# Full-height taps product in the warm-up, state output in four quarters, state inputs and the end of layer 2 in 64-column pairs

### Which function is being tuned?

```python
h = concat(edge(x), txt)                         # 333 tokens x 256
m = depthwise_conv3(layernorm(layernorm(h)))     # along the tokens
u = tanh(m @ Wi + bi)
x_state, decay = tanh(m @ Wsin + bsin), sigmoid(m @ Wd + bd)     # 64 features each
state_t = decay_t * state_(t-1) + (1 - decay_t) * x_state_t
y = sigmoid(m @ Wsel + bsel) * states @ Wso + bso                # 64 -> 256
g = sigmoid(m @ Wg + bg)
h = h + layernorm(h) + (g * y + (1 - g) * u) @ Wout + bout
z = layernorm(h)
h = h + s2 * (relu(s1 * (relu(s0 * [z, -z] @ K0) * 2) @ K1) * 2) @ K2
```

### What does the change do?

The taps product takes all 128 rows of `rows_one`, of which 127 are zeros (`ones` is 128 x 128 too), with a memset on VectorE ahead of the load, and one 64-column product of zeros is put before it. The state inputs become pairs of 64 output columns. In the steps where the mixer follows the first quarter of layer 2 (the second quarter in the first step), the last products of that quarter become such pairs. The state output becomes four products of 64 rows and 64 columns, and its waits stand before the second half of the last g product.

```diff
         row_at, row_width = spans(ROW_PARTS)
         col_at, col_width = spans(COL_PARTS)
         w_at, w_width = spans(W_PARTS)
-        rows_one = sb("rows_one", [1, 18])
-        ones = sb("ones", [1, P])
+        rows_one = sb("rows_one", [P, 18])
+        ones = sb("ones", [P, P])
         calm = sb("calm", [P, P])
         rows_all = sb("rows_all", [P, row_width])
         minus_one = sb("minus_one", [P, 1])
...
         pow2 = sig("pow2", 1, start=-1)
 
         pe_t1 = sig("pe_t1", NF)
-        pe_sd = sig("pe_sd", 3)
+        pe_sd = sig("pe_sd", 4)
         pe_u = sig("pe_u", 2 * NF)
         pe_g = sig("pe_g", 2 * NF)
-        pe_so = sig("pe_so", NF)
+        pe_so = sig("pe_so", 2 * NF)
         pe_out = sig("pe_out", NT)
         pe_t2 = sig("pe_t2", NF)
         pe_f1 = sig("pe_f1", NPAIR)
-        pe_f2 = sig("pe_f2", NPAIR)
+        pe_f2 = sig("pe_f2", NPAIR, 2)
         pe_f3 = sig("pe_f3", 2)
         pe_text = sig("pe_text", 1)
         text_lo = sig("text_lo", 1)
...
                 load_text(b + 2)
                 store(b)
 
-            sp.dma_start(rows_one[:], row_pack[0:18].unsqueeze(0)).then_inc(ld_row, 16)
+            sp.wait_ge(rows_clear, 1)
+            sp.dma_start(rows_one[0:1], row_pack[0:18].unsqueeze(0)).then_inc(ld_row, 16)
             for c, j in ((0, 0), (0, 1), (1, 1), (2, 1)):
                 sp.dma_start(img[:, 0, c, j], x[0, c, j * P:(j + 1) * P]).then_inc(ld_block[c][j], 16)
             sp.sem_inc(st_out.sem, st_out.start)
...
                        scale=mix_scale[:, f, 1:2], bias=mid_bias[:, f:f + 1]).then_inc(mid_ok.sem, 1)
 
             def gate_state(n):
-                wait(act, pe_sd, n, 1)
+                wait(act, pe_sd, n, 2)
                 act_fn(dec[:], Bk[SD:P, 0, 0:S], ACT.Sigmoid, bias=col_bd).then_inc(gates.sem, 1)
                 act_fn(xs[:], Bk[0:SD, 0, 0:S], ACT.Tanh, bias=col_bsin).then_inc(gates.sem, 1)
                 for half, (lo, hi) in enumerate(SEL_TOKENS):
-                    wait(act, pe_sd, n, 2 + half)
+                    wait(act, pe_sd, n, 3 + half)
                     rows = slice(half * SD, (half + 1) * SD)
                     act_fn(sel[:, lo:hi], Bk[rows, 1, 0:hi - lo], ACT.Sigmoid, bias=col_bsel[rows]).then_inc(gates.sem, 1)
 
...
                 rows = P if t < 2 else TXT
                 wait(dve, ln1, n, NT + 10)
                 if t == 1:
-                    wait(dve, pe_so, n, NF)
+                    wait(dve, pe_so, n, 2 * NF)
                 else:
                     wait(dve, g_ok, n, NF)
                 V.scalar_tensor_tensor(LATER_OUT[t][0:rows], h0[0:rows, t], rs1p[0:rows, t:t + 1], row_bout[0:rows],
...
                 for f in range(NF):
                     if f and n_later:
                         seed_residual(n, 1)
-                    wait(dve, pe_so, n, f + 1)
+                    wait(dve, pe_so, n, 2 * (f + 1))
                     wait(dve, u_ok, n, f + 1)
                     V.scalar_tensor_tensor(yu[:, f], A[:, f, 0:S], col_bso[:, f:f + 1], uT[:, f],
                                            ALU.add, ALU.subtract).then_inc(yz.sem, 1)
...
                     residual_bias(t, par)
 
 
+            V.memset(rows_one[:], 0.0).then_inc(rows_clear, 1)
             dve.sem_inc(fin.sem, fin.start)
             dve.wait_ge(rows_psum, 1)
             V.tensor_scalar(taps[:], Bk[:, 0, 0:18], 0.5, None, ALU.mult).then_inc(taps_set, 1)
...
             def project_part(dst, w, f, k):
                 return mm(dst, w[:, k, f * P:(f + 1) * P], mixT[:, k], start=(k == 0), stop=(k == NF - 1))
 
-            def project(dst, w, f, done):
+            def project(dst, w, f, done, last_wait=None):
 
                 for k in range(NF):
+                    if last_wait and k == NF - 1:
+                        last_wait()
                     for half in range(2):
                         lo = f * P + half * SD
                         last = mm(dst[half * SD:(half + 1) * SD], w[:, k, lo:lo + SD], mixT[:, k],
...
                 for k in range(NF):
                     wait(pe, mix, n, k + 1)
-                    last = mm(Bk[:, 0, 0:S], w_sd[:, k], mixT[:, k], start=(k == 0), stop=(k == NF - 1))
-                last.then_inc(pe_sd.sem, 1)
+                    for half in range(2):
+                        rows = slice(half * SD, (half + 1) * SD)
+                        sd = mm(Bk[rows, 0, 0:S], w_sd[:, k, rows], mixT[:, k], start=(k == 0), stop=(k == NF - 1))
+                        if k == NF - 1:
+                            sd.then_inc(pe_sd.sem, 1)
                 for k in range(NF):
                     for half, (lo, hi) in enumerate(SEL_TOKENS):
                         sel_mm = mm(Bk[half * SD:(half + 1) * SD, 1, 0:hi - lo], w_sel[:, k], mixT[:, k, lo:hi],
...
                 project_part(Bk[:, 0, 0:S], w_sd, 0, 0)
                 project_part(A[:, 0, 0:S], w_i, 0, 0)
                 wait(pe, mix, 0, 2)
-                project_part(Bk[:, 0, 0:S], w_sd, 0, 1).then_inc(pe_sd.sem, 1)
+                project_part(Bk[:, 0, 0:S], w_sd, 0, 1).then_inc(pe_sd.sem, 2)
                 for k in range(NF):
                     for half, (lo, hi) in enumerate(SEL_TOKENS):
                         sel_mm = mm(Bk[half * SD:(half + 1) * SD, 1, 0:hi - lo], w_sel[:, k], mixT[:, k, lo:hi],
...
                 for f in features:
                     project(Bk[:, f, 0:S], w_g, f, pe_g.sem)
 
+            def state_ready(n):
+                wait(pe, u_ok, n, NF)
+                wait(pe, state, n, 2 + NF)
+
+            def state_output_quarters(n):
+
+                for f in range(NF):
+                    rows = slice(f * SD, (f + 1) * SD)
+                    for half in range(2):
+                        cut = slice(half * SD, (half + 1) * SD)
+                        mm(A[cut, f, 0:S], w_so[rows, cut], selst[rows], start=True, stop=True).then_inc(pe_so.sem, 1)
+
             def state_output(n):
                 wait(pe, u_ok, n, NF)
                 for f in range(NF):
                     half = slice(f * SD, (f + 1) * SD)
                     wait(pe, state, n, 3 + f)
-                    mm(A[:, f, 0:S], w_so[half], selst[half], start=True, stop=True).then_inc(pe_so.sem, 1)
+                    mm(A[:, f, 0:S], w_so[half], selst[half], start=True, stop=True).then_inc(pe_so.sem, 2)
 
             def mixer_output(n):
 
...
                                     k == 0, k == NF - 1)
                 last.then_inc(pe_f1.sem, 1)
 
-            def layer2(n, q):
+            def layer2(n, q, paired_end=False):
                 if q == 0:
                     wait(pe, r0l_ok, n, 2)
                 if q >= 2:
...
                                 pe.wait_ge(w_ready[1], k + 1)
                                 if k % 2 == 0:
                                     wait(pe, r0l_ok, n, k // 2 + 1)
-                            last = both(LAYER2[q][:, m, 0:S], w1[:, k, lo:lo + P], k, r0h, r0l,
-                                        k == 0, k == NH - 1)
-                last.then_inc(pe_f2.sem, 1)
+                            if paired_end and m == 1 and k == NH - 1:
+                                for part in (r0h, r0l):
+                                    for half in range(2):
+                                        last = mm(LAYER2[q][half * SD:(half + 1) * SD, m, 0:S],
+                                                  w1[:, k, lo + half * SD:lo + (half + 1) * SD], part[:, k, 0:S],
+                                                  start=False, stop=(part is r0l))
+                                        if part is r0l:
+                                            last.then_inc(pe_f2.sem, 1)
+                            else:
+                                last = both(LAYER2[q][:, m, 0:S], w1[:, k, lo:lo + P], k, r0h, r0l,
+                                            k == 0, k == NH - 1)
+                if not paired_end:
+                    last.then_inc(pe_f2.sem, 2)
 
             def layer3(n, tiles, ks):
 
...
             def gated_inputs(n):
                 state_inputs(n)
                 u_inputs(n)
-                g_inputs(n)
-                state_output(n)
+                g_inputs(n, (0,))
+                project(Bk[:, 1, 0:S], w_g, 1, pe_g.sem, lambda: state_ready(n))
+                state_output_quarters(n)
 
             def step(b, mixer=True, first=False):
                 n = b + 1
...
                 if mixer and not first:
                     transposes(norm, norm_ok, n, pe_t1)
                 layer1(b, NPAIR - 1)
-                layer2(b, 0)
+                layer2(b, 0, mixer and not first)
                 if first:
                     transposes(norm, norm_ok, n, pe_t1)
                 elif mixer:
                     gated_inputs(n)
-                layer2(b, 1)
+                layer2(b, 1, first)
                 if first:
                     gated_inputs(n)
                 elif mixer:
...
             pe.wait_ge(calm_set, 1)
             keep_busy(Q[1], 2)
```

(2 more changed lines are left out.)

### Where does the old version spend its time?

The page is one execution under the profiler, slowest core; times in us unless marked ns, Lnnn a source line. Parts: engine busy times, 40 slices in busy tenths (PEclk is TensorE's granted clock), DMA queues, the critical chain, the costliest instruction groups (busy, mean ns, idle before and its releaser), DMA issues.

```text
span 334.7 us, 6289 instructions
## 1 busy us (share of the span) xinstructions
PE 329.9 (99%) x2342; PEld 232.6 (69%) x2342; DVE 259.9 (78%) x571; ACT 163.7 (49%) x295; POOL 30.0 (9%) x49
## 2 busy tenths in 40 slices
PE   8999999999999999999999999999999999999996
PEld 7866565787577766787577865787566865777665
DVE  5798989889997799888997899887997766526122
ACT  4498856277424762357515663258514644234110
POOL 5301200110000100110001100101001100100000
PEclk9999999999999999999999999999999999999999
DMA  6950040003200122002300122001200000001001
GB/s 205 324 139 0 1 134 25 12 8 97 96 9 0 45 91 78 1 3 78 120 9 0 41 64 93 9 0 41 65 9 2 26 17 0 3 0 43 0 2 41
DMA packets 15661, 16.16 MB, mean 48 GB/s; under 512 B 2375, under 2 KB 13859, under 8 KB 15639
## 3 DMA queue, kind: packets, MB, share of 16 engines
q1 hardware_dynamic: 15257, 15.52, 14.7%
q10 hardware_dynamic: 382, 0.34, 0.3%
HBM read 9.96 MB, written 2.73 MB: 38 GB/s over the span
## 4 chain that ended last, share of the span: by engine, by line
PE 96%; DVE 2%; ACT 1%; issue 0%; POOL 0%; ACTq 0%; DVEq 0%; POOLq 0%
PE psQ L1322 25%; PE psQ L1323 24%; PE psQ L1381 7%; PE psB L1248 5%; PE psA L1248 5%; PE psB L1315 4%; PE psQ L1331 3%; PE psA L1208 3%; PE psQ L1235 2%; PE psB L1257 2%; PE psQ L1392 2%; PE psA L1305 2%; PE psA L1315 2%; PE psB L1261 1%; PE psB L1322 1%; PE psB L1323 1%
## 5 line engine op out<-in xcount | busy, mean ns | idle before, releaser
L1322 PE MATMUL psQ<-r0h,w 128*128 128x333 f16 x512 | 145.8, 304 | 0.1
L1323 PE MATMUL psQ<-r0l,w 128*128 128x333 f16 x512 | 145.7, 304 | 0.0
L760 DVE SCALAR_TENSOR_TENSOR edge<-gray,taps,edge 128x512 f32<-128x512 f32 x96 | 67.1, 746 | 1.5 <-ACT edge L478 1.3
L1322 PEld LDWEIGHTS psQ<-r0h,w 128*128 128x128 f16 x512 | 49.5, 97 | 26.4 <-issue 3.7
L1323 PEld LDWEIGHTS psQ<-r0l,w 128*128 128x128 f16 x512 | 49.5, 97 | 23.2
L550 ACT ACTIVATE r<-psQ 128x666 f16<-128x666 f32 x32 | 23.2, 726 | 81.3 <-PE psQ L1323 81.3
L977 DVE SCALAR_TENSOR_TENSOR r<-psQ,r 128x666 f16<-128x666 f32 x32 | 27.2, 851 | 30.7 <-ACT r L550 30.7
L977 DVE SCALAR_TENSOR_TENSOR r0l<-psQ,r0h 128x666 f16<-128x666 f32 x24 | 20.4, 851 | 8.7 <-ACT r0h L550 8.7
L1381 PE MATMUL psQ<-w,r 128*128 128x256 f16 x224 | 26.7, 273 | 0.0
L445 POOL TENSOR_TENSOR rs<-var,neg_half 128x3 f32<-128x3 f32 x7 | 8.6, 1234 | 181.7 <-DVE var L951 181.7
L1381 PEld LDWEIGHTS psQ<-w,r 128*128 128x128 f16 x224 | 21.6, 97 | 2.9
(11 more groups left out here) (177 smaller groups left out, 501.9 us busy)
## 6 DMA issues: line engine op xcount, KB each, us to landing
img<-in_x_dram SPq DMA_DIRECT2D x7, 768.0 KB, 4.8
gray<-gray SPq DMA_DIRECT2D x12, 225.8 KB
out_dram<-outb SPq DMA_DIRECT2D x7, 256.0 KB
k_raw<-in_L_ffn_k_dram SPq DMA_DIRECT2D x1, 1024.0 KB, 6.4
w_in<-in_w_pack_dram SPq DMA_DIRECT2D x1, 704.0 KB, 7.8
h<-in_txt_dram SPq DMA_DIRECT2D x8, 77.0 KB
out_dram<-outb SPq DMA_DIRECT2D x7, 77.0 KB
img<-in_x_dram SPq DMA_DIRECT2D x4, 128.0 KB, 2.7
```

The lines of the kernel that those rows point to most:

```text
L760: V.scalar_tensor_tensor(edge[c][:], gray[:, par, dy, :, dx:dx + D], taps[:, tap:tap + 1], edge[c][:], ALU.mult, ALU.add).then_inc(edge_ac ...
L1322: mm(dst, lhs, high[:, k, 0:S], start=first, stop=False)
L1323: return mm(dst, lhs, low[:, k, 0:S], start=False, stop=last)
```

### What were the times without the change?

| | before |
|---|---|
| median of 3 runs | 336.54 us (335.99 to 336.81) |
| profiled execution, its own time | 336.52 us |
| its span | 334.7 us |
| TensorE matmul busy | 329.9 us, 99% |
| VectorE busy | 259.9 us, 78% |
| ScalarE busy | 163.7 us, 49% |
| granted TensorE clock | 1.0 |
| TensorE's part of the chain that ended last | 96% |

### What happened to the run time?

The edit hardly moved the run time (+0.19%).

| | before | changed |
|---|---|---|
| median of 20 runs | 336.48 us | 336.98 us |
| ratio, 95% interval | | 1.0019 (1.0013 to 1.0026) |
| profiled execution's span | 334.7 us | 335.4 us |

The account below looks back on a forecast made before the run. The prediction took TensorE to bound the kernel, with 96% of the chain that ended last. From 336.5 us it took 1.4 for seven mixer blocks and 0.3 for the warm-up, giving 334.8 us, range 333.2 to 336.2.

Parts of the forecast that it names:

- Both terms of the sum: The two savings subtracted from 336.5 us: 1.4 us over seven mixer blocks and 0.3 us in the warm-up.
- The later taps cost at most 0.3 us, and the warm-up gains 0.3 us in the likeliest case: In the warm-up at the start: 0.3 us gained, between 0.3 lost and 1.2 gained.
- the sign: Whole kernel: faster by over 0.3% with chance 0.68, within 0.3% 0.27, slower 0.05.
- Everything on VectorE follows those taps: In the warm-up: the tap load now waits for a memset, and all VectorE work comes after the taps; no separate size.
- A taps product without a pause may bring the clock's rise forward: In the warm-up: a full taps product may end the 634 ns convolution products, 378 ns once the clock is up, before 7 us.
- 0.2 us a block, 1.4 us over seven: Mixer blocks: state inputs save 0.05 to 0.1 us, state output 0.15, end of layer 2 zero to 0.05.
- The end of layer 2: In the mixer blocks: pairing keeps the entry count per column and moves the shape change to f16, gaining zero to 0.05 us.
- The state output was to give 0.15 us: In a mixer block: four quarters together need one row stream, near 0.58 us instead of 0.76, and the idle weight load shrinks.
- The earlier wait should not stall: Before the last g products: selected states are ready a microsecond before the state output, so the moved wait costs nothing.
- The strongest counter-case: Whole kernel: shape changes cost as before, one added at 0.1 us a block, start 0.3 us later, giving 337.5 us.

### Why the prediction missed

The main cause of the outcome is a later start. The change lets the load of the 18 taps wait for a memset; the load then lands behind image packets, the taps product starts 0.70 us later (2.15 to 2.85 us), and all further work of TensorE at the start stands behind it. The wait and its memset, put into the kernel before without the rest of the change, made it take 337.33 us instead of 336.33, ratio 1.0027 (1.0016 to 1.0038). With the old warm-up put back and the rest of the change kept, the kernel took 336.12 us, ratio 0.9986 (0.9975 to 0.9996), against 336.98 us and 1.0019 for the whole change. In the profiled pair the change gains 0.41 us in its mixer blocks and loses 1.06 us ahead of the first feed-forward product, which makes the 0.7 us by which the span grew.

Against the forecast the start is 1.36 us worse (1.06 lost, 0.3 gained forecast) and the blocks are 1.0 us worse (0.41 gained, 1.4 forecast). Both terms of the sum failed.

- **The later taps cost at most 0.3 us, and the warm-up gains 0.3 us in the likeliest case.** This step failed, and with it the sign. The prediction gave no row for its 0.3 us. The wait delays the issue by 0.18 us only (0.74 to 0.92), but the load's packet starts 0.70 us later (1.64 to 2.34), and the taps come 0.67 us later (2.80 to 3.47). In all five kernels that issue the load of one row at 0.74 us without a wait its packet starts at 1.64 to 1.66 us, ahead of the first image packet. In all four that let it wait (issue 0.91 to 1.02 us) it starts at 2.15 to 2.40 us, behind image packets. That these hold it up is the likely reason; no run took them away.
- **Everything on VectorE follows those taps.** True, but it isn't the way by which the time was lost. The first convolution starts right behind 12 entries of zero products that stand behind the taps product on TensorE, 0.28 us after its `gray` operand was ready in the kernel before and 0.20 us after it in the changed one. The taps product's delay goes through these zeros into the convolution, which starts 0.56 us later. The zeros themselves were not varied. From these rows a shorter row of zeros could bring the first convolution of the changed kernel forward by 0.2 us at most, an estimate.
- **What the prediction didn't have: the memset's place in VectorE's stream.** With a memset at the head of that stream, VectorE's first mixer tap product starts 1.17 to 1.18 us after ScalarE's, and without one 0.74 us after, in all of ten profiles. A memset of a spare tile that nothing waits for does it too, with the taps at 2.80 us; with the memset moved to GpSimd it is gone. In the profile it is 0.44 us of the 1.06. In the medians it is less sure: the spare memset cost 0.34 us with an interval that just includes none (ratio 1.0007, 0.9998 to 1.0015), and the move to GpSimd gained 0.05 to 0.2 us. Why one more instruction does this stays open; VectorE's wait for ScalarE was over 0.49 us before the product started.
- **A taps product without a pause may bring the clock's rise forward.** It wasn't shown. There still is a pause, since the load lands later: TensorE waits 0.31 us for it behind the extra zeros. The convolution products of 256 columns tell the clock: in the kernel before one entry starts every 0.43 us up to 7.12 us and every 0.22 us from 7.47 us on, so the array runs at the lower of its two levels (1.2 against 2.4 GHz) until then, though the granted clock reads 1.00 throughout. The moment of the rise scatters by itself. In one profile of the changed kernel these products still took 634 ns at 7.3 us, in another of the same code 407 ns at 6.5 us. Four kernels had the warm-up of before, and TensorE did the same in all of them up to 4.8 us. In two of these profiles the rise came after 7.1 us, in one near 5.5 us, and in one at 4.8 us, where the zero products began to come every 0.11 us instead of 0.21. The Trainium skill, "TensorE: Matmul & The Clock Gate", Part 1, says that the window in which the chip looks at TensorE's activity runs freely and isn't reset when a kernel starts, and that the same kernel has more or fewer slow products from run to run. By that rule, one profile can't tell what a warm-up is worth; the traces agree, with 1.5 us between two profiles of the same code. In the profiled pair the clock is no part of the loss, since the stretch of the convolutions took 5.31 us in both.
- **0.2 us a block, 1.4 us over seven.** The sign was right and the size over threefold too large: 0.06 us a block, 0.41 us over seven. The prediction divided whole stretches by their entries and so counted changes of shape as row streams. The state inputs went from 1.22 to 1.12 us, but not by the pairs: a full entry takes 0.28 us and a paired one 0.14 us, so eight of these take what four of those took, and the 0.10 us is the change of shape that moved out of this stretch. The end of layer 2, taken as neutral or a small gain, costs 0.12 us, since the change falls there now. The selection gained 0.04 us. The state output was to give 0.15 us, as if one row stream replaced two, and gave 0.04 (0.76 to 0.72). Its entries had run two by two before, so that it was two row streams of 0.28 us and 0.20 us of changes, and it is two row streams still. The idle weight load before it was laid to its waits, and it was 0.52 us after they had been moved, as before (0.51): it belongs to the change of shape. With the pairs in layer 2 taken out the gap came back at the state inputs, and a step was 38.41 us instead of 38.39. The Trainium skill, "TensorEngine Tiling (Array Packing)", Key Properties, says that changing the tiling mode drains TensorE, while changing only the tile does not. By that rule a change costs its gap wherever it stands; the trace agrees, with 0.09 us at the end of layer 2 (121.83 to 122.06, less 0.14) and 0.10 us at the state inputs when the pairs in layer 2 are left out.
- **The earlier wait should not stall.** Right: g takes 2.34 us before and after. In the changed kernel the selected states are ready at 127.61 us, and the matmuls behind the wait start at 127.99 us.
- **The strongest counter-case** (each change of shape costs as before and one is added, the start 0.3 us later, 337.5 us) came closer in time (336.98 measured), in part by luck. No change was added: a block has three of them before and after, and the blocks gained a little. The start alone took more than three times what it allowed.

### What carries over to other kernels?

A wait ahead of the first load of a kernel can cost more than it delays the issue, here 0.70 us for 0.18: look at which transfers get ahead of the load, and clear a tile that the load needn't wait for. Mixed matmul shapes are paid for at every change of shape, so measure the distance of single entries, and count the changes in a block before counting row streams. Filler that is meant to keep TensorE busy belongs where TensorE waits anyway. Where TensorE's own order bounds the start, filler ahead of other work delays it: one 64-column product of zeros without a wait to fill moved the first convolution by 0.32 us, and the time by 0.68 us, of which 0.43 us in the profile is slow convolutions and may be scatter.

### What was not expected of the hardware?

- A 128 x 18 memset of 0.07 us at the head of VectorE's stream makes a product 17 us later start 0.44 us later, in four profiles of four, and in none of the six without it.
- The same 18 numbers, loaded into one partition at 0.74 us, fed a product at 2.15 us. Loaded into 128 partitions at the same moment, they fed it at 4.12 us.
- The same load into one partition, issued 0.18 us later, starts its packet 0.70 us later.
- A state output in four quarters takes 0.72 us to the start of the next product, where the four paired entries of u and g that it matches take 0.56 us: 0.16 us more, with the change of shape back to full products. Another 0.09 us, for the change in front of it, lies in g's 2.34 us, where u takes 2.25 us for the same 16 entries.
